# A graph network on one core: the edge count table is cleared right behind the sort's last positions

## The chip, the core and the metric

The kernel runs on one core of a Trainium2 chip. The metric is the device time of one execution in microseconds (us). The core's engines run each its own instruction list and wait for each other through semaphores: TensorE (PE; PEld is its weight load) multiplies matrices, VectorE (DVE) and ScalarE (ACT) work on elements, GpSimd (POOL) here mostly issues gathers and scatters, and SyncE (SP) issues transfers.

## The reference, cut to what matters

```python
def reference(x, src, dst, edge_type_8, weight, root, bias, w_gate, b_gate, W, b):
    # x (1250, 1024) f32; 20000 edges src -> dst, each of one of 8 types
    out = x @ root + bias
    for r in range(8):
        mask = (edge_type_8 == r)
        sums = segment_sum(x[src] * mask[:, None], dst)
        cnt = segment_sum(mask, dst)
        out = out + (sums / maximum(cnt, 1.0)[:, None]) @ weight[r]
    z = concatenate([out, x], axis=1) @ w_gate + b_gate
    x = layernorm(x + tanh(out) * z + x * (1.0 - z))
    # second layer, with a self loop at each node
    deg = 1 + number of edges into each node;  dinv = rsqrt(deg)
    h = x @ W
    msg = h[src] * (dinv[src] * dinv[dst])[:, None]      # edges and loops
    return layernorm(x + relu(segment_sum(msg, dst) + b))
```

## The kernel before

Nodes are padded to 10 tiles of 128 rows. Float32 products are made of three matmuls on split operands: the high part of each operand times the high part of the other, and each high part times the other's low part. ScalarE makes high parts, VectorE low parts.

**The main loop of TensorE** multiplies x by 20 half matrices of 1024 x 512 (8 types and the root in two halves each, and a part of the gate). One such unit is 10 row tiles, a tile is two half tiles of 12 matmuls (`gemm`, L788), and a half tile is one step; step s is half tile s. ScalarE takes each finished tile out of PSUM (STAGE, L1094) and stores it into `y` in HBM. The eight 128 x 512 pieces of the next unit's weights are split while a unit runs, one at each even step but two: ScalarE writes WHI (L1087), VectorE WLO (`w_low`, L1323).

**The sort** runs beside tiles 0 to 68 (`SORT_TILES` = 69, so steps 0 to 138). VectorE computes for each edge a position in an order by destination tile, in ten turns of 16 edge columns; the last part of a turn is `positions`, which writes ADDR. GpSimd scatters the records of the edges to those positions in HBM (L660, 160 scatters), a turn behind. When all have landed it fetches them back as REC (L673; semaphore `sorted_in`). The sort keeps its arrays in the SBUF area WORK.

**The counts.** The second layer multiplies by a table of edge counts between nodes, COUNT (128 x 10 x 1280, int16, in the first 25.6 KB of WORK), and the self loops are ones on its diagonals. `count_setup` on VectorE waits for the records, takes them apart (L1518 to L1529: nine small instructions with the fields `t_loc`, `t_grp`, `t_dst`, `t_half`, `t_odd`, which lie in the first words of WORK), then clears the table (L1530) and writes ten diagonals (L1532). It stands ahead of step 148 (`SETUP_STEP`). From step 151 on (`COUNT_FROM`) to 216, 92 pairs of edge tiles are counted, one or two a step: VectorE writes DSTHOT (`count_hot`, L1540), ScalarE SRCHOT (L1114, L1117, from SRC_LOC), TensorE multiplies them (`count_pair`, L800: it follows the half tile of its step in TensorE's list), ScalarE moves the product to TALLY (L1142), and VectorE adds TALLY to COUNT (`count_add`, L1550). When the table is complete GpSimd stores it, and WORK is used for other things.

**The rest.** In steps 229 to 312 and 324 to 407 the messages of the first layer are summed: GpSimd gathers rows of y by REC (L699), ScalarE and VectorE scale and add them, and TensorE adds them up by node (L811, L812). The gate, the second layer and two normalizations follow.

Each engine's order is the order of the code: nothing is scheduled by a tool. In VectorE's list the place ahead of `steps(2 * SORT_TILES + 1, SETUP_STEP)` is that behind the sort. `link` makes VectorE wait until its last instruction has written.

Of the kernel before, what the change touches and what calls it, by code (L numbers as in the profile page):

```python
# [27 lines left out]
I32 = mybir.dt.int32  # L28
# [5 lines left out]
P = 128  # L34
N, D, R, E = 1250, 1024, 8, 20000
NT = (N + P - 1) // P
NPAD = NT * P
# [6 lines left out]
ETILES = 2 * NPAIR  # L44
# [55 lines left out]
class Chain:  # L100
# [5 lines left out]
    def link(self, ins):  # L106
        ins.then_inc(self.sem, 1)
        self.at = self.at + 1
        self.eng.wait_ge(self.sem, self.at)


def gnn_resnorm_kernel(nc, x, src, dst, edge_type, w_rel, w_root, b_root, w_gate, b_gate, w_gcn, b_gcn, out):
# [15 lines left out]
    with ctx:  # L128
# [10 lines left out]
        def place(name, shape, dt, where, skip=0):  # L139
            return nc.alloc_sbuf_tensor_at(name, shape, dt, offset=at[where] + skip)  # L140

        def small(name, shape, dt):
            nonlocal base
            t = nc.alloc_sbuf_tensor_at(name, shape, dt, offset=base)
            size = mybir.dt.size(dt)
            for s in shape[1:]:
                size *= s
            base += (size + 31) // 32 * 32
            return t
# [5 lines left out]
        WORK = place("WORK", [P, 7 * D], F32, "work")  # L155
# [32 lines left out]
        COUNT = WORK[:, 0:NT * NPAD // 2].bitcast(I16).rearrange("p (g n) -> p g n", g=NT)  # L188
# [26 lines left out]
        SRCHOT = place("SRCHOT", [P, 4, P], BF16, "split_hi", 4 * NCOL * 2)  # L215
        TALLY = place("TALLY", [P, 2, NCOL], I32, "split_lo")
        WORTH = place("WORTH", [P, ETILES], F32, "raw_w")
        PADREC = place("PADREC", [P, ETILES, 4], I32, "split_hi")

        BEFORE = [place(f"BEFORE{b}", [P, CHUNKS, CHUNK, NT], F32, "work", b * 4 * ECOL * NT) for b in range(2)]  # L220
# [53 lines left out]
        IDENT = small("IDENT", [P, P], F32)  # L274
# [339 lines left out]
        def _(pool):  # L614
# [15 lines left out]

            nc.gpsimd.memset(PADREC[:, :, 0:1], FAR).then_inc(pad_set, 1)
            nc.gpsimd.memset(PADREC[:, :, 1:2], 0).then_inc(pad_set, 1)
            nc.gpsimd.memset(PADREC[:, :, 2:3].bitcast(F32), -1.0).then_inc(pad_set, 1)
            nc.gpsimd.memset(PADREC[:, :, 3:4], 0).then_inc(pad_set, 1)
            pool.wait_ge(pad_set, 4)
            pool.dma_start(rec_d.rearrange("(p t) f -> p (t f)", p=P),
                           PADREC[:, :, :].rearrange("p t f -> p (t f)")).then_inc(pad_out, 16)
            pool.wait_ge(pad_out, 16)
# [666 lines left out]
        def _(dve):  # L1305
            chain = Chain(dve, dve_chain)
            link = chain.link
            V = nc.vector
# [16 lines left out]
            def w_low_next(i, jt):  # L1325
                j, k = jt // NT, jt % NT - 1
                b = (j + 1) % 2
                if 0 <= k < KT:
                    w_low(i * (2 * KT) + (KT * (j + 1) + k), k, whi[:, b, :, :], wlo[:, b, :, :], wraw[:, b, :, :])
# [179 lines left out]
                        positions(c)  # L1509


            def count_setup():
                dve.wait_ge(deg_ready, 1)
                V.tensor_reduce(DEG_MAX[:, :], DEG[:, :], AXIS_X, ALU.max).then_inc(deg_max_ready, 1)
                dve.wait_ge(sorted_in, 16)
                t_loc = WORK[:, 0:ETILES].bitcast(I32)
                t_grp = WORK[:, ETILES:2 * ETILES].bitcast(I32)
                V.tensor_scalar(t_loc, REC[:, :, 3], P - 1, None, ALU.bitwise_and)  # L1518
                link(V.tensor_scalar(t_grp, REC[:, :, 3], 7, None, ALU.logical_shift_right))
                V.memset(ONE[:, :], 1.0).then_inc(src_fields, 1)  # L1520
                V.tensor_copy(SRC_LOC[:, :], t_loc).then_inc(src_fields, 1)
                t_dst = WORK[:, 2 * ETILES:3 * ETILES].bitcast(I32)
                t_half = WORK[:, 3 * ETILES:4 * ETILES].bitcast(I32)
                t_odd = WORK[:, 4 * ETILES:5 * ETILES].bitcast(I32)
                link(V.tensor_copy(t_dst, REC[:, :, 2].bitcast(F32)))
                V.tensor_scalar(t_half, t_dst, 1, None, ALU.arith_shift_right)
                link(V.tensor_scalar(t_odd, t_dst, 1, None, ALU.bitwise_and))
                V.tensor_scalar(WORTH[:, :], t_odd, float(HIGH_CELL - 1), 1.0, ALU.mult, ALU.add)
                link(V.scalar_tensor_tensor(CELL[:, :], t_grp, float(P // 2), t_half, ALU.mult, ALU.add))  # L1529
                link(V.memset(WORK[:, 0:NT * NPAD // 2].bitcast(I32), 0))  # L1530
                for g in range(NT):
                    last = V.tensor_copy(COUNT[:, g, g * P:(g + 1) * P], IDENT[:, :])  # L1532
                link(last)

            def count_hot(pair, n):
                dve.wait_ge(cells_done, pair + (AHEAD - 1))
                for e in range(2):
                    s = (2 * n + e) % 4
                    tile = bass.ds(pair * 2 + e, 1)
                    last = V.tensor_scalar(DSTHOT[:, s, :], COLS[:, :], CELL[:, tile], WORTH[:, tile], ALU.is_equal, ALU.mult)  # L1540
                last.then_inc(hot_ready, 1)
# [39 lines left out]
            def message_step(pair, run):  # L1581
                msg_sum(pair, pair % SLOTS, run)
                if pair >= SLOTS - 1:
                    msg_add(pair - (SLOTS - 1), pair - (SLOTS - 1), run)
                msg_low(pair, pair % SLOTS, run)
# [15 lines left out]
            def upper_gate_work(s):  # L1601

                t, odd = divmod(s - (STEPS_GEMM - 7), 2)
                if 0 <= t < NT and not odd:
                    u0_sum(t)
                t, odd = divmod(s - (STEPS_GEMM - 2), 2)
                if 0 <= t < NT and not odd:
                    u0_low(t)

            def steps(start, end, pairs={}, pair_step=None, messages={}, run=None):  # L1610
                for s in range(start, end):
                    for pair in pairs.get(s, ()):
                        pair_step(pair)
                    if s % 2 == 0 and s % SUBSTEPS > 0:
                        w_low_next(s // SUBSTEPS, s % SUBSTEPS // 2 - 1)
                    if s >= STEPS_GEMM - 12:
                        upper_gate_work(s)
                    for pair in messages.get(s, ()):
                        message_step(pair, run)
# [13 lines left out]
            def start_sums(run):  # L1633
                dve.wait_ge(bias_in, run * 16 + 16)
                V.tensor_copy(U[:, 1:NT, :], U[:, 0:1, :].to_broadcast([P, NT - 1, HW])).then_inc(work_clear, 1)
                dve.wait_ge(work_clear, run + 1)

            steps(2 * SORT_TILES + 1, SETUP_STEP)
            count_setup()
            steps(SETUP_STEP, SUMS0_STEP, COUNT_PAIRS, count_step)  # L1640
            for row in raw[4:]:
                V.memset(row, 0.0)
            dve.wait_ge(count_out, 16)
            for row in raw[:4]:
                last = V.memset(row, 0.0)
# [237 lines left out]
```

## Time and profile before

| | us |
|---|---|
| median of three runs | 1677.58 |
| the three runs | 1674.4, 1677.58, 1681.58 |
| span of the profiled execution, first to last instruction | 1656.7 |
| PE busy in it | 1610.8 |
| DVE busy in it | 1121.2 |
| ACT busy in it | 681.7 |
| POOL busy in it | 713.1 |

The profile is of one execution. A busy time is the sum of an engine's instructions; "idle before" is how long an engine stood ahead of an instruction, and behind `<-` stands what ended it. "issue" is time for which the profile shows no cause. The granted clock of TensorE is given as a share of its full speed, 2.4 GHz. The chain of waits follows the work that ended last back through its releasers.

### The profile page before, as it was taken

The page shows a single profiled execution, that of the slowest core. Times are in us where ns is not written, and L with a number is a line of the kernel's source. Part 1 is how long each engine was busy: PE and PEld are TensorE (multiplying, and loading weights), DVE is VectorE, ACT ScalarE, POOL GpSimd, SP SyncE. Part 2 cuts the span into 40 slices and gives each one's busy share as a digit, 9 for nine tenths or more (in the row PEclk, how much of TensorE's full clock was granted, in tenths as well). Part 3 has the DMA queues.
Part 4 walks back from the last instruction along what each step waited for, and adds up shares of the span by engine and source line. Part 5 has one row for each costly group of instructions (what it writes and reads, how often), then busy time and mean ns, then how long its engine had stood idle before and what let it go on. Part 6 is the DMA issues. An engine that isn't in the chain of part 4 may idle for free.

```text
span 1656.7 us, 23835 instructions
## 1 busy us (share of the span) xinstructions
PE 1610.8 (97%) x7947; PEld 1305.6 (79%) x7947; DVE 1121.2 (68%) x1885; ACT 681.7 (41%) x1239; POOL 713.1 (43%) x649
## 2 busy tenths in 40 slices
PE   8999999999999999999999999999999998999997
PEld 6888888888877777788778778777787886888886
DVE  3856655555266666748878775578787958676586
ACT  4211111111168888825556553455555643221100
POOL 1000877777600000037767772676776605322000
PEclk9999999999999999999999999999999999999999
DMA  6322445344312121167767774776777885756743
GB/s 218 114 86 82 129 109 138 104 128 123 94 51 77 58 74 61 64 230 225 233 212 228 230 226 151 214 233 209 218 223 246 300 283 187 255 193 216 272 157 115
DMA packets 122124, 280.34 MB, mean 169 GB/s; under 512 B 23142, under 2 KB 24406, under 8 KB 121872
## 3 DMA queue, kind: packets, MB, share of 16 engines
q0 software_dynamic: 38256, 104.17, 22.0%
q1 hardware_dynamic: 46912, 98.19, 18.4%
q10 hardware_dynamic: 36832, 76.44, 12.3%
q8 instruction: 65, 1.06, 0.3%
q14 instruction: 59, 0.48, 0.1%
HBM read 209.97 MB, written 83.10 MB: 177 GB/s over the span
## 4 chain that ended last, share of the span: by engine, by line
PE 73%; POOL 14%; issue 6%; DVE 4%; ACT 2%; DMA 1%; ACTq 0%; DVEq 0%; SPq 0%; POOLq 0%
PE PG L788 47%; POOL records L660 13%; PE PG L977 6%; PE PG L1044 5%; PE PG L884 3%; PE PM L811 3%; PE PM L800 3%; PE PM L812 3%; PE PG L950 2%; ACT TALLY L1142 1%; PE PM L829 1%; DMA WRAW<-in_L_gnn_weight_dram 0%; ACT SRCFAR L1114 0%; PE PM L770 0%; POOL EDGE_ROWS L646 0%
## 5 line engine op out<-in xcount | busy, mean ns | idle before, releaser
L788 PE MATMUL PG<-WHI,XHI 128*128 128x512 f32 x1600 | 635.8, 397 | 4.6 <-DVE WLO L1323 3.0
L788 PE MATMUL PG<-WHI,XLO 128*128 128x512 f32 x1600 | 625.6, 391 | 1.0 <-issue 0.9
L788 PE MATMUL PG<-WLO,XHI 128*128 128x512 f32 x1600 | 625.5, 391 | 1.0 <-issue 1.0
L788 PEld LDWEIGHTS PG<-WHI,XHI 128*128 128x128 f32 x1600 | 301.7, 189 | 68.9 <-issue 4.9
L788 PEld LDWEIGHTS PG<-WHI,XLO 128*128 128x128 f32 x1600 | 301.4, 188 | 66.0 <-issue 2.2
L788 PEld LDWEIGHTS PG<-WLO,XHI 128*128 128x128 f32 x1600 | 301.8, 189 | 63.1 <-issue 3.2
L1094 ACT ACTIVATE STAGE<-PG 128x512 f32<-128x512 f32 x200 | 118.4, 592 | 429.1 <-PE PG L788 384.3
L1323 DVE TENSOR_TENSOR WLO<-WRAW,WHI 128x512 fp32r<-128x512 f32 x176 | 121.5, 692 | 226.8 <-ACT WHI L1087 196.5
L699 POOL DMA_INDIRECT WORK<-y,REC x184 | 205.6, 1117 | 99.0 <-issue 50.1
L660 POOL DMA_INDIRECT records<-RREC,IDX x160 | 210.0, 1313 | 61.0 <-issue 43.7
L699 POOL DMA_INDIRECT RAW<-y,REC x184 | 206.3, 1121 | 68.6 <-issue 50.9
L1571 DVE TENSOR_TENSOR WORK<-WORK,PM 128x512 f32 x184 | 125.1, 680 | 42.9 <-PE PM L812 22.1
L1550 DVE TENSOR_TENSOR WORK<-WORK,TALLY 128x1280 int16 x92 | 75.7, 823 | 55.7 <-ACT TALLY L1142 52.7
L1087 ACT ACTIVATE WHI<-WRAW 128x512 fp32r<-128x512 f32 x176 | 109.7, 624 | 7.3 <-ACT STAGE L1094 3.6
L681 POOL DMA_DIRECT2D edge_count<-WORK x1 | 0.6, 647 | 251.3 <-DVE WORK L1550 251.3
L739 POOL TENSOR_TENSOR RSTD<-VAR,MINUS_HALF 128x1 f32<-128x1 f32 x20 | 11.0, 550 | 187.0 <-DVE VAR L1694 187.0
L1123 ACT ACTIVATE RAW<-RAW,REC 128x512 f32<-128x512 f32 x92 | 66.2, 719 | 53.2 <-DMA RAW<-y,REC 35.6
L1123 ACT ACTIVATE WORK<-WORK,REC 128x512 f32<-128x512 f32 x92 | 66.1, 719 | 48.9 <-DMA WORK<-y,REC 39.3
L1142 ACT ACTIVATE TALLY<-PM 128x640 int32<-128x640 f32 x92 | 64.8, 705 | 44.1 <-PE PM L800 41.4
L1129 ACT ACTIVATE SPHI<-RAW 128x512 fp32r<-128x512 f32 x92 | 57.8, 628 | 58.1 <-DVE RAW L1557 45.3
L1129 ACT ACTIVATE SPHI<-WORK 128x512 fp32r<-128x512 f32 x92 | 57.8, 628 | 57.4 <-DVE WORK L1557 37.7
L811 PE MATMUL PM<-SPHI,ONEHOT 128*128 128x512 f32 x184 | 72.5, 394 | 8.6 <-issue 8.3
(266 smaller groups left out, 2314.1 us busy)
## 6 DMA issues: line engine op xcount, KB each, us to landing
y<-STAGE ACTq DMA_DIRECT2D x220, 256.0 KB
WRAW<-in_L_gnn_weight_dram SPq DMA_DIRECT2D x128, 256.0 KB
EDGE_ROWS<-edge_rows POOLq DMA_DIRECT2D x10, 1000.0 KB
WRAW<-in_L_gnn_w_gate_dram SPq DMA_DIRECT2D x32, 256.0 KB
WORK<-y SPq DMA_DIRECT2D x15, 512.0 KB, 4.6
WORK<-x SPq DMA_DIRECT2D x10, 512.0 KB, 4.7
WORK<-in_x_dram SPq DMA_DIRECT2D x9, 512.0 KB, 3.5
XROWS<-in_x_dram SPq DMA_DIRECT2D x9, 512.0 KB
```

The source lines that it names most:

```text
L660: pool.indirect_dma_start(out=rec_d, out_offset=bass.IndirectOffsetOnAxis(ap=IDX[0:EPART, b, j:j + 1], axis=0), in_=RREC[0:EPART, b, j, :] ...
L699: pool.indirect_dma_start(out=raw[tile % (2 * SLOTS)], out_offset=None, in_=y_d[0:(run + 1) * YROWS, :], in_offset=bass.IndirectOffsetOnAx ...
L788: last = pe.matmul(PG[:, bank, :], lhs[:, k, t * P:(t + 1) * P], rhs[:, j % 2, k, :], start=(k == 0 and n == 0), stop=(k == KT - 1 and n = ...
L811: pe.matmul(PM[:, slot, :], ONEHOT[:, slot, :], sp_hi[:, slot, :], start=True, stop=False)
L977: last = pe.matmul(PG[:, h_bank(t) + h, :], lhs[:, k * P:(k + 1) * P], rhs[:, k, h * HW:(h + 1) * HW], start=(m == 0 and n == 0), stop=(m ...
L1044: last = pe.matmul(PG[:, 2 * b + h, :], c_hi[:, s * P:(s + 1) * P], part[:, h * HW:(h + 1) * HW], start=(s == order[0] and n == 0), stop=( ...
L1087: nc.scalar.activation(high[:, k, :], raw[:, k, :], ACT.Copy).then_inc(w_hi, 1)
L1094: nc.scalar.activation(STAGE[:, b, :], PG[:, jt % 4, :], ACT.Copy).then_inc(evac_done, 1)
L1123: nc.scalar.activation(raw[2 * slot], raw[2 * slot], ACT.Copy, scale=REC[:, 2 * pair, 1:2].bitcast(F32)).then_inc(row_scaled, 1)
L1129: nc.scalar.activation(sp_hi[:, slot, :], raw[2 * slot + 1], ACT.Copy).then_inc(msg_hi, 1)
L1323: V.tensor_tensor(low[:, k, :], raw[:, k, :], high[:, k, :].bitcast(F32), ALU.subtract).then_inc(w_split, 1)
L1571: V.tensor_tensor(acc, acc, PM[:, n % SLOTS, :], ALU.add).then_inc(pair_added, 1)
```

## The change

A function `clear_counts` takes the clear of the table and the ten diagonals out of `count_setup`, and is called right behind the sort's last tile. The fields of the records lie no more in WORK but in an array of their own, FIELDS, in the area that TALLY uses later. The rest of `count_setup` stays.

```diff
+        FIELDS = place("FIELDS", [P, 5, ETILES], I32, "split_lo")
...
+            def clear_counts():
+
+                link(V.memset(WORK[:, 0:NT * NPAD // 2].bitcast(I32), 0))
+                for g in range(NT):
+                    last = V.tensor_copy(COUNT[:, g, g * P:(g + 1) * P], IDENT[:, :])
+                link(last)
+
             def count_setup():
...
                 dve.wait_ge(sorted_in, 16)
-                t_loc = WORK[:, 0:ETILES].bitcast(I32)
-                t_grp = WORK[:, ETILES:2 * ETILES].bitcast(I32)
+                t_loc, t_grp, t_dst, t_half, t_odd = (FIELDS[:, n, :] for n in range(5))
...
-                t_dst = WORK[:, 2 * ETILES:3 * ETILES].bitcast(I32)
-                t_half = WORK[:, 3 * ETILES:4 * ETILES].bitcast(I32)
-                t_odd = WORK[:, 4 * ETILES:5 * ETILES].bitcast(I32)
...
                 link(V.scalar_tensor_tensor(CELL[:, :], t_grp, float(P // 2), t_half, ALU.mult, ALU.add))
-                link(V.memset(WORK[:, 0:NT * NPAD // 2].bitcast(I32), 0))
-                for g in range(NT):
-                    last = V.tensor_copy(COUNT[:, g, g * P:(g + 1) * P], IDENT[:, :])
-                link(last)
...
+            clear_counts()
             steps(2 * SORT_TILES + 1, SETUP_STEP)
             count_setup()
```

VectorE's list behind the sort's last positions (ADDR), before. The WLO row is the piece of the sort's last tile and the pieces of steps 144 and 146:

```order
L1471 ISA O_TILE<-O_TILE,O_HALF 125x32
L1472 SCALAR_TENSOR_TENSOR ADDR<-O_LANE,O_TILE 125x16
L1323 TENSOR_TENSOR WLO<-WRAW,WHI 128x512 x3
L1514 TENSOR_REDUCE DEG_MAX<-DEG 128x1
L1518 TENSOR_SCALAR WORK<-REC 128x184
L1519 TENSOR_SCALAR WORK<-REC 128x184
```

The same place with the change:

```order
L1472 ISA O_TILE<-O_TILE,O_HALF 125x32
L1473 SCALAR_TENSOR_TENSOR ADDR<-O_LANE,O_TILE 125x16
L1324 TENSOR_TENSOR WLO<-WRAW,WHI 128x512
L1515 MEMSET WORK 128x6400
L1517 CAST WORK<-IDENT 128x128 x10
L1324 TENSOR_TENSOR WLO<-WRAW,WHI 128x512 x2
L1522 TENSOR_REDUCE DEG_MAX<-DEG 128x1
L1525 TENSOR_SCALAR FIELDS<-REC 128x184
```

The clear (MEMSET) and the diagonals (CAST) now stand between the first and the second of the three WLO pieces. The second place is VectorE's list from the last field (CELL) to the first DSTHOT, before; the two WLO are those of steps 148 and 150:

```order
L1528 TENSOR_SCALAR WORTH<-WORK 128x184
L1529 SCALAR_TENSOR_TENSOR CELL<-WORK 128x184
L1530 MEMSET WORK 128x6400
L1532 CAST WORK<-IDENT 128x128 x10
L1323 TENSOR_TENSOR WLO<-WRAW,WHI 128x512 x2
L1540 TENSOR_SCALAR DSTHOT<-COLS,CELL,WORTH 128x640 x4
```

And with the change:

```order
L1531 TENSOR_SCALAR FIELDS<-FIELDS 128x184
L1532 TENSOR_SCALAR WORTH<-FIELDS 128x184
L1533 SCALAR_TENSOR_TENSOR CELL<-FIELDS 128x184
L1324 TENSOR_TENSOR WLO<-WRAW,WHI 128x512 x2
L1540 TENSOR_SCALAR DSTHOT<-COLS,CELL,WORTH 128x640 x4
```

Clear and diagonals are gone from between CELL and the WLO pieces. The lists of the other engines are as they were.

## Rows read from the trace of the kernel before

**Rows 1.** The page, busy time of each engine, share of the span, instructions.

```profile
PE 1610.8 (97%) x7947; PEld 1305.6 (79%) x7947; DVE 1121.2 (68%) x1885; ACT 681.7 (41%) x1239; POOL 713.1 (43%) x649
```

**Rows 2.** TensorE's waits (us in total, times, longest); idle before all of L811 (us, times).

```profile
PE PM L800 <- DVE DSTHOT L1540: 6.7, 7, 3.3
...
  issue: 20.8, 19
```

**Rows 3.** Timeline of TensorE: start us, us, what; in brackets the idle before.

```profile
463.05 0.39 PE L788 MATMUL PG<-WHI,XLO 128*128 128x512 f32 x1
466.78 1.25 PE L800 MATMUL PM<-DSTHOT,SRCHOT 128*128 128x320 bf16 x4 [3.35 <-DVE DSTHOT L1540]
...
472.64 0.72 PE L800 MATMUL PM<-DSTHOT,SRCHOT 128*128 128x320 bf16 x4
...
475.73 0.39 PE L788 MATMUL PG<-WHI,XLO 128*128 128x512 f32 x1
475.96 1.26 PE L800 MATMUL PM<-DSTHOT,SRCHOT 128*128 128x320 bf16 x8
```

**Rows 4.** The chain of waits: start us, us, what.

```profile
451.04 3.24 DMA REC<-records
...
456.16 0.27 DVE CELL L1529
456.43 1.39 issue
457.81 5.40 DVE WORK L1530
...
464.72 0.57 DVE WLO L1323
...
465.93 0.81 DVE DSTHOT L1540 x2
```

**Rows 5.** Stretches: us, each engine's busy time, PEclk, DMA share, GB/s.

```profile
467.63:472.64 5.01, 5.01 (x14) 3.77 (x13) 2.23 (x4) 2.90 (x6) 0.00 (x0) 0.54 0.14 52
```

**Rows 6.** Timeline of VectorE.

```profile
426.54 0.69 DVE L1323 TENSOR_TENSOR WLO<-WRAW,WHI 128x512 fp32r<-128x512 f32 x1 [3.70 <-ACT WHI L1087]
442.86 0.69 DVE L1323 TENSOR_TENSOR WLO<-WRAW,WHI 128x512 fp32r<-128x512 f32 x1 [15.63 <-ACT WHI L1087]
...
463.24 1.44 DVE L1532 CAST WORK<-IDENT 128x128 int16<-128x128 f32 x10
```

**Rows 7.** Timeline of ScalarE.

```profile
453.08 0.62 ACT L1087 ACTIVATE WHI<-WRAW 128x512 fp32r<-128x512 f32 x1
...
458.52 0.62 ACT L1087 ACTIVATE WHI<-WRAW 128x512 fp32r<-128x512 f32 x1
...
459.82 0.51 ACT L1117 ACTIVATE SRCHOT<-SRCFAR,ONE 128x256 bf16<-128x256 f16 x1
...
473.39 0.70 ACT L1142 ACTIVATE TALLY<-PM 128x640 int32<-128x640 f32 x1 [2.31 <-PE PM L800]
```

**Rows 8.** Timeline of TensorE, its next wait in the count stage.

```profile
512.35 0.72 PE L800 MATMUL PM<-DSTHOT,SRCHOT 128*128 128x320 bf16 x4 [0.25 <-DVE DSTHOT L1540]
```

**Rows 9.** Timelines of GpSimd and VectorE, in three places.

```profile
172.73 2.23 DVE L1445 TENSOR_TENSOR SAME<-EDGE_ROWS,T_DST 125x2000 f16<-125x2000 f16 x1
...
173.20 2.82 POOL L660 DMA_INDIRECT records<-RREC,IDX  x1 [0.30 <-issue]
...
427.62 1.18 POOL L660 DMA_INDIRECT records<-RREC,IDX  x1 [0.30 <-issue]
...
722.79 4.95 DVE L1635 COPY WORK<-WORK 128x4608 f32<-128x4608 f32 x1 [2.72 <-DMA WORK<-in_L_gnn_bias_dram]
...
723.79 1.00 POOL L699 DMA_INDIRECT WORK<-y,REC  x1 [0.30 <-issue]
```

**Rows 10.** TensorE's longest wait at L811, and the stretch behind it (columns as rows 5).

```profile
1118.98 0.47 PE L811 MATMUL PM<-SPHI,ONEHOT 128*128 128x512 f32 x1 [2.67 <-issue]
...
1119.00:1122.00 3.00, 3.00 (x13) 2.48 (x14) 2.78 (x6) 2.25 (x4) 1.97 (x2) 1.00 0.17 50
```

## The prediction, written before the change was timed

> **What bounds the kernel now.** I read the page first. TensorE is busy for 97% of the span and VectorE for 68% [rows 1], so a step of VectorE can cost time only where TensorE stands and waits for it. The waits of TensorE come next [rows 2]: the largest one that names VectorE is L800 (the count matmuls) waiting for DSTHOT, 6.7 us in 7 waits, and one of these alone is 3.3 us. The timeline of TensorE shows where it is [rows 3]. The last matmul of half tile 151 starts at 463.05. One step later a count matmul follows the last matmul of its half tile by 0.23 us (475.73 to 475.96), so the first one could start at 463.28. It starts at 466.78, which is 3.50 us late.
>
> The chain of waits around that place tells why [rows 4]. The sorted records are fetched at 451.04, behind GpSimd's last scatter, and are back in SBUF 3.24 us later, at 454.28. VectorE makes the fields from them until 456.43, is idle for 1.39 us, clears the table (5.40 us), writes ten diagonals (1.44 us, [rows 6]), makes two pieces of the low weights (464.72 to 465.93, so 0.61 us each), and then the first pair of DSTHOT. TensorE is released by that pair. The clear and the diagonals stand between the arrival of the records and the first count matmul although they read nothing of the records.
>
> The second loss is behind the wait. The granted clock was 0.54 from 467.63 to 472.64 [rows 5], so TensorE ran near its lower level, 1.2 GHz, after standing still for 3.4 us. A pair and a half tile took 472.64 - 466.78 = 5.86 us there, against 475.96 - 472.64 = 3.32 us one step later [rows 3]. That is 2.54 us.
>
> **The clear and the ten diagonals, moved.** In the order of VectorE they now stand behind the low weights of the sort's last tile and ahead of everything else. On the trace of before that piece of weights starts at 426.54 and lasts 0.69 us, and VectorE's next work is the piece at 442.86, after 15.63 us of idling [rows 6]. The clear (5.40) and the diagonals (1.44) with some 0.1 between them need 6.9 us of that, 427.2 to about 434.2, and 8.7 us stay free behind them. What hides them is the wait for the next weights. Price on TensorE there: zero. Without this cover (were the idle stretch shorter than 6.9 us) the piece at 442.86 would start late by the difference, at most 6.9 us; its unit of weights is read by TensorE only some tiles later, when all eight pieces are there. VectorE's busy time stays as it is.
>
> **Own memory for the fields.** The same nine instructions on the same 184 elements write to FIELDS in place of the first words of WORK. Without this, the early clear would be overwritten; with it, nothing of the nine changes in length. I take zero, for lack of anything in the rows that tells two SBUF places apart. FIELDS lies where TALLY lies, and TALLY is first written after the first count matmul, behind the last use of the fields; no new wait appears. Nothing is moved on TensorE, ScalarE, GpSimd or SyncE, and no DMA is moved.
>
> **When the first DSTHOT is ready now.** The fields still end at 456.43. The two pieces of low weights of steps 148 and 150 come next. The first has had its input since 453.70 (453.08 + 0.62) and can start at once; the second needs the high part that ScalarE starts at 458.52 and that takes 0.62 us [rows 7], so it starts at about 459.18. The next instruction starts 0.61 us behind it, at 459.79, and TensorE followed the start of the DSTHOT pair by 0.85 us (465.93 to 466.78), so DSTHOT is ready at about 460.64. The other operand of the count matmul, SRCHOT, is made by ScalarE at 459.82 in 0.51 us and is there by 460.33 [rows 7]. TensorE arrives at 463.28: **2.64 us of slack**, and the wait is gone. If the idle 1.39 us reappear ahead of the low weights, they lie ahead of the piece that waits for ScalarE anyway (456.43 + 1.39 + 0.61 = 458.43, before 459.18) and cost nothing.
>
> **What is late next.** With the wait goes the slow clock, since TensorE doesn't stand. The count stage then goes on at the pace at which it goes on now. Is that pace TensorE's? After the restart ScalarE was idle for 2.31 us ahead of the second TALLY, waiting for TensorE [rows 7], and the next wait of TensorE for DSTHOT comes at 512.35, with 0.25 us [rows 8]. So for 39 us behind the gap TensorE sets the pace, and the 2.54 us count in full. The small waits (6.7 - 3.3 = 3.4 us in six) stay.
>
> **The sum.** 3.50 for the wait and 2.54 for the clock are 6.04 us off TensorE's path. All that follows (the weights, the stores of y, the gathers, the last stage) is released by counts of TensorE's tiles or by work that is itself behind the count pairs, so it moves forward as a whole. Span: 1656.7 - 6.0 = 1650.7. Outside the span lie 1677.58 - 1656.7 = 20.9 us; they stay. The median becomes 1677.58 - 6.04 = **1671.5 us**, 0.36% less.
>
> **GpSimd beside the clear.** This is the one unknown. In the old place GpSimd had nothing to scatter; in the new one its scatters of records are running, five of them would start beside the clear and the diagonals, the first at 427.62 [rows 9], and they are on the chain that delivers the records. Some VectorE instructions hold GpSimd back: the scatter that starts at 173.20, within a SAME instruction that reads two tensors in SBUF, takes 2.82 us in place of 1.18. But another long one, with one input, doesn't: beside the 4.95 us copy L1635 the gathers of GpSimd take 1.00 us [rows 9], no more than those clear of it. The clear reads nothing and the diagonals read one tensor, so the copy is the nearer row. I take zero; the lower end is zero too, since nothing can make a scatter shorter than when VectorE is idle, and the upper end is that GpSimd stands for the whole clear, 6.84 us.
>
> The Trainium skill, SBUF — State Buffer, section "Who interferes with whom", says that a VectorE instruction with at most one SBUF input outside the two-port modes leaves GpSimd alone, but that copies and casts can enter such a mode and then lock GpSimd out for the whole instruction. By that rule the clear is free and the ten casts could hold a scatter back, by 1.44 us at most, which is within the slack; the trace agrees for instructions with two inputs, and has no scatter beside these casts.
>
> **Rival 1: GpSimd stands during the clear.** Records 6.84 us later, fields at 463.27, two pieces of weights (both inputs there), DSTHOT from about 464.5, TensorE at 465.4: it waits for 2.1 us and gains 1.4 by that. The clock may or may not fall: it was 1.00 behind a wait of 2.67 us at 1118.98 [rows 10] and fell behind one of 3.35 us [rows 3, 5]. So 1.4 to 4.0 us are gained: 1673.6 to 1676.2 us, and with the 1.39 us of idling again ahead of the weights, 1677.6. For it: SAME's row. Against it: L1635's row. Chance 0.10.
>
> **Rival 2, the slower side: each scatter beside the clear is stretched as by SAME.** Five times 2.82 - 1.18 = 1.64 us are 8.2 us. DSTHOT is then as late as now from a delay of 6.9 us on, if the idle 1.39 us come back (456.43 + 1.39 + 0.05 + 1.21 + 0.85 = 459.93, against 466.78). At 8.2 us TensorE starts 1.35 us later than before: 1678.9 us. Against it: the waits of SAME are those of an instruction with two inputs, and five in a row are nowhere in the trace. Chance 0.02.
>
> **Rival 3: ScalarE and VectorE pace the count stage.** Then only the earlier start counts, the slow clock was hidden behind their work, and the gain is 3.5 us: 1674.1 us. For it: the small waits from 512.35 on. Against it: the idle 2.31 us of ScalarE. Chance 0.08.
>
> **Rival 4: the gathers fall otherwise.** In the message stages TensorE waits at L811 for 20.8 us in 19 waits [rows 2], for rows gathered from HBM beside weight loads. That sum isn't fixed by the program. Were it half as much again, +10.4, the result would be 1681.9; were it half, 1661.1. The order and distances of these transfers don't change with the edit, so I give each 0.06.
>
> **How the numbers follow.** The forecast has 0.68. The three runs of before lie from 1674.4 to 1681.6, so medians may be 2 to 3 us off. A measurement of this kernel can tell about 0.5% from no change, 8.4 us, that is a time below 1669.2. The forecast is 2.3 us above that bound: a quarter of its chance, 0.17, and 0.05 of the better half of rival 4 make 0.22 for faster. Over 1686.0 lies only the tail of rival 4's worse half and of rival 2: 0.03. The rest, 0.75, is within 0.5%. The range goes from 1667 (forecast with medians 4.5 us off) to 1678 (rival 1 with its idling); it leaves out most of rival 4, rival 2 and tails, some 0.15.
>
> **What would show it.** In the new trace the clear should start near 427.2, with scatters of 1.18 us beside it and the records back near 454.3. The first count matmul should follow its predecessor by 0.23 us, near 463.3, with a granted clock of 1.00 behind it, and the count matmul now at 475.96 should stand near 469.9. The wait of 3.3 us at L800 should be missing from TensorE's waits, and 3.4 us left. Scatters above 2 us beside the clear mean rival 1 or 2; a shift of 6 us at 476 that has shrunk to 3.5 by 700 means rival 3; a shift of 6 us at 700 that isn't there at 1300, with another sum at L811, means rival 4. The forecast is wrong if TensorE finds some other wait in front of its first count matmul.

## Result and profile after

| | before | changed |
|---|---|---|
| median, us | 1679.37 | 1671.71 |
| lowest to highest of 14 runs each, us | 1672.55 to 1686.53 | 1659.27 to 1680.38 |
| span of the profiled execution, us | 1656.7 | 1666.4 |

The ratio is 0.9953, with a 95% interval of 0.9934 to 0.9972: 0.47% less, by the interval between 4.7 and 11.1 us; the two medians lie 7.7 us apart. Two more comparisons of the same kernel follow below. The two profiled spans stand the other way round, and the experiments come back to that.

TensorE's first count matmuls with the change (L801 now), which answer to [rows 3]; in TensorE's timeline the columns are start, duration, instruction:

```profile
459.27 0.39 PE L789 MATMUL PG<-WHI,XLO 128*128 128x512 f32 x1
459.50 0.72 PE L801 MATMUL PM<-DSTHOT,SRCHOT 128*128 128x320 bf16 x4
...
462.82 0.72 PE L801 MATMUL PM<-DSTHOT,SRCHOT 128*128 128x320 bf16 x4
```

The first group starts 0.23 us behind the last matmul of its half tile, with no idle time in brackets, and the second 3.32 us later. The granted clock of that stretch, against 0.54 in [rows 5]:

```profile
459.50:462.82 3.32, 3.32 (x17) 2.51 (x17) 0.83 (x1) 2.45 (x6) 0.00 (x0) 1.00 0.00 0
```

VectorE's timeline, which answers to [rows 6]. The bracket is the idle time before:

```profile
422.77 0.69 DVE L1324 TENSOR_TENSOR WLO<-WRAW,WHI 128x512 fp32r<-128x512 f32 x1 [3.68 <-ACT WHI L1088]
424.74 5.39 DVE L1515 MEMSET WORK<- 128x6400 int32 x1 [1.28 <-issue]
430.17 1.80 DVE L1517 CAST WORK<-IDENT 128x128 int16<-128x128 f32 x10
439.16 0.69 DVE L1324 TENSOR_TENSOR WLO<-WRAW,WHI 128x512 fp32r<-128x512 f32 x1 [7.19 <-ACT WHI L1088]
...
452.50 0.34 DVE L1533 SCALAR_TENSOR_TENSOR CELL<-FIELDS 128x184 f32<-128x184 int32 x1
452.88 0.69 DVE L1324 TENSOR_TENSOR WLO<-WRAW,WHI 128x512 fp32r<-128x512 f32 x1
455.41 0.69 DVE L1324 TENSOR_TENSOR WLO<-WRAW,WHI 128x512 fp32r<-128x512 f32 x1 [1.83 <-ACT WHI L1088]
456.02 1.51 DVE L1540 TENSOR_SCALAR DSTHOT<-COLS,CELL,WORTH 128x640 bf16<-128x640 f16 x4
```

The clear and the diagonals lie in the idle stretch, 7.19 us of which are left. The weights now come right behind CELL, the second of them waits for ScalarE, and DSTHOT is ready at 456.02 + 0.85 = 456.87, 2.63 us before TensorE arrives at 459.50. GpSimd's scatters beside the clear, in GpSimd's timeline:

```profile
425.37 1.17 POOL L661 DMA_INDIRECT records<-RREC,IDX  x1 [0.30 <-issue]
426.85 1.18 POOL L661 DMA_INDIRECT records<-RREC,IDX  x1 [0.30 <-issue]
428.34 1.18 POOL L661 DMA_INDIRECT records<-RREC,IDX  x1 [0.31 <-issue]
429.82 1.19 POOL L661 DMA_INDIRECT records<-RREC,IDX  x1 [0.31 <-issue]
431.32 1.23 POOL L661 DMA_INDIRECT records<-RREC,IDX  x1 [0.30 <-issue]
```

None is stretched beside the clear (424.74 to 430.13).

### The profile page after: what moved, and what is told of

Its sections match the earlier page's. It is cut to its first block, busy times and chain, and to the rows that moved or that the text cites. A ratio compares the mean times of both kernels' runs of the same rounds, so it can differ in the third digit from the quotient of the medians.

```text
span 1666.4 us, 23836 instructions
## 1 busy us (share of the span) xinstructions
PE 1616.6 (97%) x7947; PEld 1307.5 (78%) x7947; DVE 1120.9 (67%) x1885; ACT 681.3 (41%) x1239; POOL 710.1 (43%) x649
## 3 DMA queue, kind: packets, MB, share of 16 engines
q8 instruction: 65, 1.06, 0.3%
## 4 chain that ended last, share of the span: by engine, by line
PE 89%; DVE 3%; ACT 2%; issue 2%; DMA 2%; POOL 1%; ACTq 0%; DVEq 0%; SPq 0%; POOLq 0%
PE PG L789 64%; PE PG L978 6%; PE PG L1045 5%; PE PM L812 3%; PE PM L801 3%; PE PM L813 3%; PE PG L885 2%; PE PG L951 2%; DMA y<-STAGE 1%; PE PM L847 1%; ACT TALLY L1143 1%; PE PM L830 1%; ACT SRCFAR L1115 0%; PE PM L771 0%; PE PM L960 0%
## 5 line engine op out<-in xcount | busy, mean ns | idle before, releaser
L1124 ACT ACTIVATE RAW<-RAW,REC 128x512 f32<-128x512 f32 x92 | 66.0, 717 | 33.1 <-DMA RAW<-y,REC 20.2
```

What stands on the lines that cost most here:

```text
L1124: nc.scalar.activation(raw[2 * slot], raw[2 * slot], ACT.Copy, scale=REC[:, 2 * pair, 1:2].bitcast(F32)).then_inc(row_scaled, 1)
```

## Experiments

I measure one stretch in each trace: from the start of the last matmul of half tile 151 to the second group of count matmuls. It was 9.59 us before and is 3.55 us with the change. It starts from TensorE's own mark, so what moved the whole trace earlier or later doesn't count.

**One part alone: the fields' memory without the move.**

```diff
-            clear_counts()
             steps(2 * SORT_TILES + 1, SETUP_STEP)
             count_setup()
+            clear_counts()
```

> The fields of the records in their own memory, the clear and the diagonals left in count_setup behind them: the move is undone, the rest of the change stays. I measure the stretch from the last matmul of half tile 151 to the second group of count matmuls (before: 463.05 to 472.64, 9.59 us; with the change: 459.27 to 462.82, 3.55 us). My theory (the gain is the move alone): 9.6 us, TensorE waits 3.3 us, granted clock near 0.54 behind it, time as before within 0.2%. Rival (the other memory matters too, by a bank or a dependence): a stretch other than 9.6 us, or a time that differs from before by more than the interval.

Ratio to before 1.0008 (0.9985 to 1.003). Its timeline of TensorE has the wait again, and the slow clock behind it:

```profile
459.42 0.39 PE L789 MATMUL PG<-WHI,XLO 128*128 128x512 f32 x1
463.30 1.25 PE L801 MATMUL PM<-DSTHOT,SRCHOT 128*128 128x320 bf16 x4 [3.49 <-DVE DSTHOT L1540]
...
469.10 0.72 PE L801 MATMUL PM<-DSTHOT,SRCHOT 128*128 128x320 bf16 x4
```

The stretch is 9.68 us. The memory of the fields is worth nothing that these numbers show; the gain is the move.

**The changed kernel again**, in the same comparison, without an edit.

> The changed kernel once more, for its interval beside fields_only on one chip and for a second trace. My theory (3.5 us of waiting and 2.5 us of slow clock): a stretch of 3.55 us again, 0.36% faster than before, and the same difference to fields_only. Rival (there is a further gain in the message stages, which the 14 runs' 0.47% hint at): 0.47% or more, and fewer waits of TensorE in the message stages than in the trace of before. By my theory these waits (from 740 us on) only vary from one execution to the next.

1670.0 us against 1677.04, ratio 0.9964 (0.9939 to 0.9989), that is the 0.36% of my theory, stretch 3.55 us. The waits of the message stages are not fewer than in the trace of before but more (TensorE's idle times between the last count matmul and the last message matmul add up to 20.2 us, against 13.2). fields_only, which has the old order and was timed in the same comparison, has 19.8 us of them, and its message stages took as long as those of moved_again (610.5 us both). So no further gain shows there; the rival falls.

**Slack and the price of a wait: DSTHOT made late on purpose.** The edit, with N = 3, 6 and 8, each profiled once:

```diff
             def count_step(pair):
+                if pair == 0:
+                    for _ in range(N):
+                        link(V.memset(WORK[:, NT * NPAD // 2:7 * D], 0.0))
```

> The changed kernel with three extra clears of 768 words each in front of the first DSTHOT pair (some 2.3 us more on VectorE, no part of the result depends on them). If 2.6 us of slack are there: no wait of TensorE, stretch 3.55 us, clock 1.00. If the slack is less than I worked out (DSTHOT is needed earlier, for its weight load), a wait of up to 1 us.

> As before with six extra clears, some 4.6 us. TensorE waits 4.6 - 2.6 = 2.0 us. Theory A (a wait of this length leaves the clock at 1.00, as behind the 2.67 us at L811): stretch 3.55 + 2.0 = 5.5 us. Theory B (any wait of 2 us brings the clock down, as at L950 in the trace of before): 3.55 + 2.0 + 2.5 = 8.1 us.

> The changed kernel with eight extra clears of 768 words in front of the first DSTHOT pair, some 6.2 us: TensorE waits 6.2 - 2.6 = 3.6 us, as long as before the change. If the slow clock comes from the length of the wait: granted clock near 0.54 behind it and a stretch (last matmul of half tile 151 to the second group of count matmuls) of 3.55 + 3.6 + 2.5 = 9.7 us. If the slow clock had another cause (the place of the long clear, what runs beside it): 7.2 us at clock 1.00.

Each extra clear took 0.925 us from start to start, more than the 0.77 I had put in (VectorE's timeline, N = 3):

```profile
457.86 0.70 DVE L1577 MEMSET WORK<- 128x768 f32 x1
458.78 0.70 DVE L1577 MEMSET WORK<- 128x768 f32 x1 [0.23 <-DVE WORK L1577]
459.71 0.70 DVE L1577 MEMSET WORK<- 128x768 f32 x1 [0.23 <-DVE WORK L1577]
```

TensorE's first count group came later than 0.23 us behind its predecessor by:

| N | N x 0.925 us | group late by | difference | group to next group | stretch |
|---|---|---|---|---|---|
| 3 | 2.78 | 0.15 | 2.63 | 3.33 | 3.71 |
| 6 | 5.55 | 2.93 | 2.62 | 4.91 | 8.07 |
| 8 | 7.40 | 4.77 | 2.63 | 4.90 | 9.90 |

The slack of the changed kernel is 2.63 us three times, where 2.64 was forecast. The numbers of the expectations for the waits (0, 2.0, 3.6) were low by the length of the extra clears, not by the slack. Behind the waits of N = 6 and 8 the clock fell, with the long clear some 30 us away, so a wait can bring the slow clock without it; here theory B of N = 6 is nearer. But neither N = 6 nor N = 8 cost the 2.5 us that I had expected for it: 4.91 - 3.32 = 1.59 and 4.90 - 3.32 = 1.58. That their stretches came out near the 8.1 and 9.7 us of the expectations is luck: the waits were some 1 us longer and the slow clock 0.9 us cheaper. Theory B also said that any wait of 2 us brings the clock down, and that doesn't hold, as the second trace of the kernel before shows further below. TensorE's timeline with N = 8, and the stretch behind the wait (columns as rows 5) with a clock of 0.65 on the average, which lies between the two levels of 0.5 and 1.0, so that only a part of the stretch was slow:

```profile
464.47 1.03 PE L801 MATMUL PM<-DSTHOT,SRCHOT 128*128 128x320 bf16 x4 [4.62 <-DVE DSTHOT L1540]
```

```profile
464.47:469.37 4.90, 4.90 (x17) 3.69 (x17) 2.19 (x5) 2.91 (x6) 0.00 (x0) 0.65 0.09 36
```

**Does an instruction with two inputs hold GpSimd back?**

```diff
-                link(V.memset(WORK[:, 0:NT * NPAD // 2].bitcast(I32), 0))
+                same = XHI[:, 0:NT * NPAD // 2].bitcast(I32)
+                link(V.tensor_tensor(WORK[:, 0:NT * NPAD // 2].bitcast(I32), same, same, ALU.bitwise_xor))
```

> The changed kernel, with the table cleared by an instruction that reads two tensors in SBUF (the split x against itself, exclusive or, 128 x 6400 int32) instead of one that reads none. Theory A (two inputs in SBUF hold GpSimd back, none don't: why the clear is free in its new place): a scatter that starts within it stands to its end, some 5.6 us longer than 1.18; the records are back 5.6 us later, TensorE waits about 1.0 us, stretch 4.5 us. Theory B (it is the length or the writes of an instruction, and the plain clear was only lucky): scatters of 1.18 us here too, no wait, stretch 3.55 us.

Timelines of this kernel: VectorE's clear, GpSimd's scatters around it, and TensorE's wait:

```profile
424.46 6.82 DVE L1516 TENSOR_TENSOR WORK<-XHI 128x6400 int32<-128x6400 int32 x1
...
423.48 1.18 POOL L661 DMA_INDIRECT records<-RREC,IDX  x1 [0.30 <-issue]
424.96 7.37 POOL L661 DMA_INDIRECT records<-RREC,IDX  x1 [0.30 <-issue]
432.64 1.24 POOL L661 DMA_INDIRECT records<-RREC,IDX  x1 [0.30 <-issue]
...
462.25 0.72 PE L801 MATMUL PM<-DSTHOT,SRCHOT 128*128 128x320 bf16 x4 [1.50 <-DVE DSTHOT L1541]
```

One scatter stood until the clear was over: 7.37 us, 6.2 more than the usual 1.18 (5.6 expected). The fields are made as much later, and TensorE waited 1.5 us (1.0 expected; stretch 5.18 us against 4.5). The wait is that short because late records have more room than a late DSTHOT: 2.63 us and the 1.83 us for which the second piece of weights waits for ScalarE anyway. That is theory A, in one execution. The same table cleared by an instruction without inputs stretched no scatter. The Trainium skill, SBUF — State Buffer, section "Who interferes with whom", says that a VectorE instruction with at most one SBUF input, outside the two-port modes, leaves GpSimd alone and that one with two contends with a GpSimd instruction that reads SBUF; the traces agree with both (1.17 to 1.19 us beside the plain clear, 7.37 us beside this one). They differ from a remark of the Trainium skill in that section, with a reason marked as inferred, that a tensor_tensor doesn't stall the DMAs of GpSimd: the scatter that stood is such a DMA.

**Only the order: the clear behind the second DSTHOT pair.**

```diff
-            clear_counts()
             steps(2 * SORT_TILES + 1, SETUP_STEP)
...
                 count_hot(pair, pair)
+                if pair == 1:
+                    clear_counts()
                 if pair > 0:
```

> The clear and the diagonals not in the idle stretch but behind the second DSTHOT pair, ahead of the first addition into the table: VectorE works as much as before between the records and step 153, but the first count matmuls don't wait for it. If only the order counts (the first DSTHOT): stretch 3.55 us and clock 1.00, then a wait of about 1 us ahead of the third pair, so 5 us less than before at that point and a time 0.3% below before. If VectorE's load in this stretch counts: the wait of 3.3 us comes back at the second or third pair with the slow clock behind it, and the time is as before.

Ratio 0.9998 (0.997 to 1.0026): as before, not the 0.3% less that I had expected. The first two groups came without a wait (stretch 3.55 us), but the third waited, and a slow clock followed. Timelines of VectorE and TensorE, and behind them the stretch from the third group on:

```profile
459.31 5.39 DVE L1515 MEMSET WORK<- 128x6400 int32 x1 [1.28 <-issue]
464.73 1.45 DVE L1517 CAST WORK<-IDENT 128x128 int16<-128x128 f32 x10
467.24 0.83 DVE L1550 TENSOR_TENSOR WORK<-WORK,TALLY 128x1280 int16 x1 [1.06 <-issue]
468.10 0.69 DVE L1324 TENSOR_TENSOR WLO<-WRAW,WHI 128x512 fp32r<-128x512 f32 x1
468.71 0.80 DVE L1540 TENSOR_SCALAR DSTHOT<-COLS,CELL,WORTH 128x640 bf16<-128x640 f16 x2
...
469.56 1.25 PE L801 MATMUL PM<-DSTHOT,SRCHOT 128*128 128x320 bf16 x4 [2.77 <-DVE DSTHOT L1540]
```

```profile
469.50:474.50 5.00, 4.61 (x14) 2.97 (x15) 4.00 (x8) 3.50 (x8) 0.00 (x0) 0.50 0.01 3
```

I had left out 1.28 and 1.06 us of idling on both sides of the clear and the diagonals, and so a wait of 1 us became 2.8. What the rival said is what happened: the wait came back at the third pair with the slow clock behind it. From the last matmul of half tile 151 to the fourth group it took 16.80 us, against 16.76 before and 10.72 with the change. The clear must lie in an idle stretch of VectorE; to lie behind the first DSTHOT isn't enough.

**The kernel before, N = 6 and the changed kernel on other occasions.** No edits to the kernels.

> The kernel before, for a second trace of it. What lies between its first and last message matmul (L811, L812) took 590.8 us in the first trace, and 608.8 to 621.7 us in eight traces of kernels that have the same message stages. Theory A (the first trace of before was a lucky execution; the message stages vary by themselves): some 605 to 620 us here, and a span near 1675. Theory B (the message stages of the kernel before are faster by 20 us, and the change gives a part of its gain back there): 590 us again, span near 1657. The stretch at the first count matmuls is 9.6 us by both.

> The changed kernel with six extra clears in front of the first DSTHOT pair, timed this time: one look gave 1690.7 us, 20 us above the changed kernel, though its count stage was only 4 us longer. Theory A (chance in the message stages): median near 1670 + 4 = 1674 us, at most 1679, and message matmuls over 608 to 622 us. Theory B (a delay of this size shifts gathers into collisions with weight loads): near 1690 us again.

> The kernel before, for a third trace. In the first TensorE ran at a granted clock near 0.54 behind its 3.4 us wait (stretch 9.6 us, from the last matmul of half tile 151 to the second group of count matmuls), in the second a wait of 3.3 us left a pair and a half tile at their usual 3.3 us (stretch 6.95 us). Theory A (whether the clock falls behind this wait is chance): either value again, nothing between 7.2 and 9.4 us. Theory B (it depends on the length, 3.35 against 3.28 us): the stretch goes with the wait, 9.6 us at 3.35 us and more.

> The changed kernel a third time, timed on the same chip as before_third. The wait of 3.5 us is gone in each execution, the 2.5 us of slow clock only in those that had it. If both are paid in most executions: 0.36% below before. If the clock term is rare: 0.21% (3.5 us). Stretch 3.55 us by both. Where the message stages are shorter (median of before near 1662 instead of 1677 us) the difference should be the same in us, since the stages behind the count matmuls aren't touched.

| trace | late by | clock, group to next | group to next group | stretch | first to last message matmul | span |
|---|---|---|---|---|---|---|
| before | 3.50 | 0.53 | 5.86 | 9.59 | 590.8 | 1656.7 |
| before_again | 3.43 | 1.00 | 3.29 | 6.95 | 591.4 | 1654.2 |
| before_third | 3.75 | 0.68 | 4.77 | 8.75 | 606.6 | 1669.5 |
| fields_only | 3.65 | 0.54 | 5.80 | 9.68 | 610.5 | 1673.7 |
| late6 | 2.93 | 0.65 | 4.91 | 8.07 | 621.7 | 1688.9 |
| late6_again | 2.92 | 0.66 | 4.86 | 8.01 | 598.5 | 1659.0 |
| changed | 0 | 1.00 | 3.32 | 3.55 | 611.9 | 1666.4 |
| moved_again | 0 | 1.00 | 3.32 | 3.55 | 610.5 | 1666.8 |
| moved_third | 0 | 1.00 | 3.32 | 3.55 | 617.5 | 1674.4 |

TensorE's timeline in before_again, then the stretch behind the wait in before_again and the one in before_third:

```profile
466.16 0.72 PE L800 MATMUL PM<-DSTHOT,SRCHOT 128*128 128x320 bf16 x4 [3.28 <-DVE DSTHOT L1540]
```

```profile
466.16:469.45 3.29, 3.29 (x16) 2.51 (x17) 1.48 (x3) 2.42 (x6) 0.00 (x0) 1.00 0.00 0
```

```profile
464.88:469.65 4.77, 4.77 (x16) 3.46 (x17) 1.84 (x4) 2.91 (x6) 0.00 (x0) 0.68 0.02 9
```

In before_again TensorE was idle for 3.28 us, and the clock was not slow at all. In before_third 1.45 us were lost to it. So the clock's price is anything from 0 to 2.54 us in the same kernel, and both theories of before_third fall: a stretch of 8.75 us lies between the two values, and it doesn't grow with the wait (3.59 us idle cost less than 3.35).

Of before_again's two theories neither stands as I put it. Its message stages took 591.4 us again, for theory B; but late6_again, which is the changed kernel with a delay, took 598.5 in the same comparison, where late6 took 621.7, and fields_only has the old order and took 610.5. And the median of the kernel before was 1662.23 us (13 runs) in that comparison, against 1679.37, 1677.04, 1676.51 and 1681.27 in the four others. The short message stages go with the occasion, not with the order of the clear. The results name the chip: number 11 on this occasion, 4 on the last and 1 on the two others (that of the first comparison isn't named). Chip 11 was used once, so whether the chip makes the difference is not shown. N = 6 was timed there at 1659.22 us, ratio 0.9983 (0.9958 to 1.0008), which fits theory A: a delay of 2.9 us with its slow clock leaves little of the gain. The changed kernel itself wasn't timed on that occasion. Of the 22 us that the first trace of N = 6 was above moved_again in the same comparison, 11 lie in the message stages (621.7 against 610.5) and 6 behind them.

moved_third: 1672.89 against 1681.27 us, ratio 0.9958 (0.9938 to 0.9978), that is 0.42%. It excludes the 0.21% only just (0.22% is the interval's near end), and says nothing on the occasion of the short message stages, since it fell on another.

## Why the prediction was right, and where it wasn't

**The bound and the wait.** TensorE's wait at the first count matmul was the cost, and it went. [rows 3] gave 3.50 us; four traces of the old order have 3.43 to 3.75. The first count group follows its predecessor by 0.23 us in all three traces of the change. fields_only shows that the move did it.

**The cover.** The clear lies in the idle stretch, and 7.19 us are left of it, where 8.7 were forecast. The 1.5 us are the clear's 1.28 us of idling before it, which I had called idle 1.39 us without a cause in [rows 4] and had not carried along, and 0.36 us more for the diagonals, 1.80 against 1.44. Neither touched TensorE.

**The slack.** 2.64 us forecast from [rows 4, 7], 2.63 in the trace of the change and by the three delays. This term was exact.

**The slow clock.** This is the term that was mis-sized. I took 2.54 us from one execution as what each one pays. The four traces of the old order paid 2.54, 2.48, 1.45 and 0: 1.6 on the average. The mean stretch of the four is 8.74 us, of the change 3.55, so 5.2 us is what the profiles show for the gain at that point, not 6.0. [rows 10] had already shown a wait of 2.67 us without it; I used that for rival 1 and should have put it as a bound on the main term too: 3.5 to 6.0 us.

**Does it last to the end?** From the last matmul of half tile 151 to VectorE's maximum of the degrees (L1653 before, L1654 now), behind the count stage, took 274.5, 272.1, 273.8 and 274.9 us in the old order and 269.1, 268.9 and 269.2 in the new one: 273.8 and 269.1 on the average, 4.7 us of the 5.2. The same time was 268.9 us with N = 3, 273.2 twice with N = 6 and 274.9 with N = 8, so a delay at the first count matmul is still there at the end of the count stage. Of the 0.5 us that is lost the traces explain a part: with the change a seventh small DSTHOT wait of 0.27 us stands at 690.91, and all small ones together are 0.2 us more than in the old order. TensorE's waits with the change, against 6.7 in 7 in [rows 2]:

```profile
PE PM L801 <- DVE DSTHOT L1540: 3.5, 7, 0.9
```

So rival 3 (only 3.5 us) did not happen. Behind this point the message stages vary by more than the whole gain, so the last third can only be judged by the medians: 7.7, 7.0 and 8.4 us in three comparisons, with intervals that all hold 4.7 to 6.0 us. All three lie above both, but the ratios of the same comparisons, 0.9953, 0.9964 and 0.9958, stand for 7.9, 6.0 and 7.1 us, and their intervals reach down to 4.7 us and less, so the excess is within the noise. Whether something else is gained behind the count stage is open. One thing in the traces leans that way: from the start of the last message matmul to the end of the span the four traces of the old order took 325.5 to 326.3 us and the three of the change 323.4 to 324.5. But N = 3, with a count stage as short, took 325.4 and N = 8, with the wait, 324.4, so it isn't shown to belong to the move.

**GpSimd.** Zero was right, and the reason fits what was tried: two inputs in SBUF held a scatter, none didn't, and for one input there is the copy of 4.95 us in [rows 9]. Rivals 1 and 2 were priced rightly as to mechanism: the experiment with two inputs is rival 1, with one scatter standing (7.37 us) and not five stretched ones as in rival 2.

**Rival 4.** The message stages did move, by 20 us, more than the 10.4 that I had allowed, but with the occasion. The first trace of before (590.8 us) seems to come from one with short ones. That would also be why its span had 20.9 us to the median of the runs: the changed kernel's profiled run took 1668.23 us with a span of 1666.4, so only 1.8 us lie outside a span. With 1.8 us added the traced execution of before took some 1658.5 us, less than any of its 14 runs. My words that 20.9 us "lie outside the span" were wrong; the forecast didn't depend on them, since the difference was taken off the median.

**The number.** 1671.5 forecast, 1671.71 measured: this close by luck, since two misses cancel. The gain was 7.7 us and not 6.0, but the median of before rose from 1677.58 (three runs) to 1679.37 (fourteen). It is within 0.5%, as was thought likeliest, by 0.03%.

## What to carry to other kernels

A step that needs none of the data that the critical engine's next operand is waiting for belongs in an earlier idle stretch of its engine; read the stretch's length in the timeline, and check whether an instruction placed there reads two tensors in SBUF while GpSimd issues scatters on the path. A slow clock behind a stall is a gain on top of the stall, but give it as a range from zero, even if the one trace at hand shows it in full. Measure a few microseconds of gain as a stretch between two marks of the engine that is the bound, since here the whole time varied by 20 us between occasions.

## What the runs showed of the hardware

A memset's row is shorter than the memset. The clear of 6400 words reads 5.39 us in each of its places, and each time VectorE is "idle" for 1.28 to 1.40 us before it; with two inputs and 6400 words the instruction took 6.82 us and had no idle time before it. 5.39 + 1.28 = 6.67 us for 6400 words are 1.04 ns a word, against 0.84 by the row. Four memsets of 512 words that no link holds apart show the same in the kernel before. VectorE's timeline and the profile of their line (shortest/median/longest in ns):

```profile
709.38 2.11 DVE L1642 MEMSET RAW<- 128x512 f32 x4
```

```profile
L1642 DVE MEMSET RAW<- x4: 485/485/485, 709.4 to 711.0; 128x512 f32 x4
```

They start (2.11 - 0.485) / 3 = 0.54 us apart, 1.06 ns a word, though a row reads 0.485. The 768 linked words (row 0.70, start to start 0.925) take 1.20 ns a word, with the wait for the last write in it. Count a memset with the idle time ahead of it.

Beside GpSimd's scatters one of the ten diagonals (casts of 128 x 128 from f32 to int16) took 0.59 us instead of 0.22, and 1.80 us went by for all instead of 1.45. The median of the ten stayed at 0.218. The profile of line L1517 in the changed kernel, and where no scatter ran beside it, in the kernel with the clear behind the second pair (shortest/median/longest in ns):

```profile
L1517 DVE CAST WORK<-IDENT x10: 206/218/590, 430.2 to 431.7; 128x128 int16<-128x128 f32 x10
```

```profile
L1517 DVE CAST WORK<-IDENT x10: 220/221/229, 464.7 to 466.0; 128x128 int16<-128x128 f32 x10
```

It was VectorE that stood; the two scatters beside the diagonals took 1.19 and 1.23 us. In all seven traces with scatters beside the diagonals the longest cast (0.57 to 0.64 us) ends 0.02 to 0.03 us behind the end of a scatter. The Trainium skill, in the section named above, has casts among the instructions that can contend with GpSimd for the pair of ports that the two share, where the one that issues second stands; what the traces show would fit that. That it was the ports isn't shown: without scatters the casts go by 0.14 us apart, 1.07 ns an element, no faster than a word of a memset. It cost 0.4 us.
